# A page's result products issued ahead of the transposition of h, in a paged mixture-of-experts kernel

## The chip, the core and the metric

The kernel runs on one core of one Trainium2 chip. The metric is device time in microseconds (us) of one execution; the times below are of repeated runs of the same program.

## The reference

Two layers follow each other over 10000 rows of 512 features: a graph layer (three 512x512 products, a sum of messages over 5000 edges, a gate) and a mixture of eight small experts, of which each row uses the best two. The change lies in the second:

```python
gate_logits = jnp.einsum('bsd,de->bse', x, Wg)
topv, topi = jax.lax.top_k(gate_logits, K)          # K = 2 of E = 8
w = jax.nn.softmax(topv, axis=-1)
gw = jnp.sum(w[..., None] * jax.nn.one_hot(topi, E, dtype=x.dtype), axis=-2)
for e in range(n_experts):
    h = silu(einsum('bsd,df->bsf', x, W[e])) * einsum('bsd,df->bsf', x, V[e])
    y = y + gw[..., e:e + 1] * einsum('bsf,fd->bsd', h, W2[e])
```

## The kernel before

The first 835 us or so compute the graph layer tile by tile, write its rows to HBM, and sort the rows into classes, one for each pair of experts. Each class is cut into pages of 128 rows. The last stage, of which this study is, walks over PAGES = 106 pages; all rows of a page use the same two experts.

Every engine has its program written out by hand, in order, and semaphores tie the programs together. An engine never passes over an instruction that waits. For page s the steps are:

- GpSimd gathers the page's rows from HBM into page_x (load_page, line 767), up to six pages ahead.
- TensorE transposes them, four 128x128 pieces (page_transpose, line 1420, by ident). **T** below.
- ScalarE copies the transposed page to pageT_hi (line 959), VectorE subtracts it from the original to get pageT_lo (page_low, line 987): two parts carry float32 precision through the rounded type.
- TensorE makes both experts' hidden products, twelve of 256 columns (hidden_products, line 1573). **Z** below. The experts' weights are addressed by a register.
- ScalarE takes the silu (line 965), VectorE makes h from two products (hidden, line 1380).
- TensorE transposes h, two pieces (h_transpose, line 1581). **H** below.
- ScalarE copies it to hT (hT_high, line 971), VectorE corrects the lower half (hT_low, line 987, tile hT).
- TensorE makes the result, four products of 512 columns (experts_out, line 1589). **Y** below. It starts with a wait for hT_lo.
- VectorE adds page_x and writes page_out (page_sum, line 1395), and GpSimd scatters it to HBM (line 780).

The registers that pick a page's experts are loaded for two pages at a time: pairs_of, on every even s, a TENSOR_LOAD of six registers at line 1562 on TensorE's sequencer. It stands right behind the hidden products of page s + 1.

ScalarE's and VectorE's loops run with offsets of their own, and the change doesn't touch them:

```python
for s in range(PAGES):        # ScalarE
    page_high(s + 2)
    gate_of_hidden(s + 1)
    hT_high(s)
for s in range(PAGES):        # VectorE
    page_low(s + 2)
    hidden(s + 1)
    hT_low(s)
    if s > 0:
        page_sum(s - 1)
```

The TensorE program with these functions:

Of the kernel before, what the change touches and what calls it, by code (L numbers as in the profile page):

```python
# [32 lines left out]
def after(eng, sem, count):  # L33
    if count > 0:
        eng.wait_ge(sem, count)


def gnn_experts_kernel(nc, x, xT, src_rows, src_cols, dst_cols, val_cols, w1, w2, w3, b1, b2, b3,
# [58 lines left out]
    with ExitStack() as ctx:  # L97
# [1313 lines left out]
        def _(pe):  # L1411
# [138 lines left out]
            def page_transpose(s):  # L1550
                if s < PAGES:
                    pe.wait_ge(page_ld[s % PAGE_RING], 16 * (s // PAGE_RING + 1))
                    after(pe, pageT_lo, s - 1)
                    transposed(p_pageT[s % 2], page_x[s % PAGE_RING]).then_inc(pageT_ps, 1)
# [3 lines left out]
            def pairs_of(s):  # L1558

                n = min(2, PAGES - s)  # L1560
                regs = pair_regs[s // 2 % 2][0:3 * n]
                pe.reg_load(regs, pair_i[0:1, s:s + n, 0:3])
                values = [pe.snap(reg, min_val=0, max_val=last) for reg, last in zip(regs, (NE - 1, NE - 1, ENTRIES - 2) * n)]
                return {s + i: values[3 * i:3 * i + 3] for i in range(n)}

            def hidden_products(s, pair):

                pe.wait_ge(pageT_lo, s + 1)
                after(pe, h_rdy, 2 * (s - 1))
                hi, lo = pageT[s % 2]  # L1570
                for c in range(C):
                    for n, (rows, b) in enumerate(((hi, 0), (hi, 1), (lo, 0))):
                        done = nc.tensor.matmul(by_expert(s), rows[:, c, :], wVt[:, bass.ds(pair[2], 2), c, b, :],  # L1573
                                                start=c + n == 0, stop=c + n == C + 1)
                done.then_inc(z_ps, 1)

            def h_transpose(s):
                pe.wait_ge(h_rdy, 2 * s + 2)
                after(pe, hT_lo, s - 1)
                for e in range(2):  # L1580
                    done = nc.tensor.transpose(p_hT[s % 2][:, e * P:(e + 1) * P],  # L1581
                                               h[s % 2][:, e, :, :].rearrange("p a f -> p (a f)"), ident[:, :])
                done.then_inc(hT_ps, 1)

            def experts_out(s, pair):
                pe.wait_ge(hT_lo, s + 1)
                after(pe, out_rdy, s - 1)
                for n, (e, b) in enumerate(((0, 0), (0, 1), (1, 0), (1, 1))):
                    done = nc.tensor.matmul(p_y[s % 2][:, :], hT[s % 2][:, e, :],  # L1589
                                            wOp[b][:, bass.ds(pair[e], 1), :].rearrange("p a d -> p (a d)"),  # L1590
                                            start=n == 0, stop=n == 3)
                done.then_inc(y_ps, 1)
# [16 lines left out]
            for s in range(PAGES):  # L1609
                page_transpose(s + 2)  # L1610
                if s + 1 < PAGES:
                    hidden_products(s + 1, pairs[s + 1])
                    if s % 2 == 0 and s + 2 < PAGES:
                        pairs.update(pairs_of(s + 2))
                h_transpose(s)
                if s > 0:
                    experts_out(s - 1, pairs.pop(s - 1))
            experts_out(PAGES - 1, pairs[PAGES - 1])


# [48 lines left out]
```

## Time and profile before

| | |
|---|---|
| median of 3 runs | 1203.17 us (1201.99 to 1203.47) |
| the profiled execution's own time | 1199.2 us |
| its span (first to last instruction) | 1197.4 us |
| TensorE busy in the span | 1075.9 us (90%) |
| VectorE, ScalarE, GpSimd busy | 75%, 46%, 69% |
| mean granted TensorE clock | 0.954 |
| stretch of the page stage at steady pace | 870 to 1180 us |

The span is 1.8 us shorter than the execution's own time. Times in the rows are from the span's start. A matmul's end is modelled by the profiler, its start is recorded, so distances between starts are what counts. [...]

### The profile page before, as it was taken

Reading aid. Unit: us, or ns where it says so; the run is one execution under the profiler, and the core shown is the slowest. Engines: PE = TensorE matmul, PEld = TensorE weight load, DVE = VectorE, ACT = ScalarE, POOL = GpSimd, SP = SyncE. Lnnn points to the kernel's source line nnn. Section 1 sums busy time; section 2 is a strip of 40 time slices with the busy share of each in tenths; the row PEclk is TensorE's granted clock in tenths of the full one; section 3 lists DMA queues with packets and bytes.
Section 4 is the critical chain, followed back from the end, with each engine's and each line's share of the span. In section 5 each row is a group of like instructions: output and inputs, shape, how many; then the busy total and the mean of one; then the engine's idle time right before and its main releaser. Section 6 shows DMA issues by size and latency. Waiting matters only on the chain. (4 is left out here: it accounts for less than half of the span.)

```text
span 1197.4 us, 21741 instructions
## 1 busy us (share of the span) xinstructions
PE 1075.9 (90%) x6065; PEld 914.6 (76%) x6065; DVE 899.6 (75%) x2098; ACT 545.2 (46%) x1317; POOL 832.2 (69%) x1035
## 2 busy tenths in 40 slices
PE   4798989999999899998989999983699999999995
PEld 2687877777777678876878788773589898888895
DVE  6567678888887398888888878783377777777774
ACT  2333333333334266566555566566544444444342
POOL 1867377777666567987889888897366666666663
PEclk9899899999999989999999999995699999999998
DMA  8999967677766777777677776740244444444300
GB/s 300 334 384 375 321 142 160 157 167 168 163 159 132 211 242 232 210 215 231 198 202 218 218 216 200 213 157 19 86 136 149 148 143 153 148 156 148 117 23 1
DMA packets 108530, 220.13 MB, mean 184 GB/s; under 512 B 19586, under 2 KB 24706, under 8 KB 108416
## 3 DMA queue, kind: packets, MB, share of 16 engines
q1 hardware_dynamic: 79520, 155.95, 40.0%
q0 software_dynamic: 28896, 62.79, 20.8%
q8 instruction: 55, 0.90, 0.3%
q14 instruction: 59, 0.48, 0.1%
HBM read 129.79 MB, written 103.05 MB: 194 GB/s over the span
## 5 line engine op out<-in xcount | busy, mean ns | idle before, releaser
L1415 PE MATMUL bank<-w_hi,xT_hi 128*128 128x512 f32 x624 | 260.5, 417 | 24.6 <-DVE gate_in L1058 19.7
L1415 PE MATMUL bank<-w_hi,xT_lo 128*128 128x512 f32 x624 | 249.8, 400 | 0.0
L1415 PE MATMUL bank<-w_lo,xT_hi 128*128 128x512 f32 x624 | 248.8, 399 | 0.0
L780 POOL DMA_INDIRECT out_rows<-page_out,row_of x106 | 107.5, 1014 | 92.9 <-DVE page_out L1395 50.4
L1573 PE MATMUL bank<-wV_trail,pageT_hi 128*128 x848 | 167.2, 294 | 0.2 <-DVE pageT_lo L987 0.2
L1415 PEld LDWEIGHTS bank<-w_hi,xT_hi 128*128 128x128 f32 x624 | 121.3, 194 | 51.6 <-DVE gate_in L1058 23.4
L1415 PEld LDWEIGHTS bank<-w_hi,xT_lo 128*128 128x128 f32 x624 | 120.5, 193 | 27.5
L1415 PEld LDWEIGHTS bank<-w_lo,xT_hi 128*128 128x128 f32 x624 | 121.8, 195 | 24.0 <-issue 0.8
L767 POOL DMA_INDIRECT page_x<-out_rows,row_of x106 | 108.2, 1021 | 41.8 <-issue 40.1
L1573 PEld LDWEIGHTS bank<-wV_trail,pageT_hi 128*128 128x128 f32 x848 | 131.7, 191 | 0.7 <-issue 0.6
L629 POOL DMA_INDIRECT agg<-messages_out,target x40 | 64.7, 1618 | 88.2 <-DVE target L1166 53.9
L1573 PE MATMUL bank<-wV_trail,pageT_lo 128*128 x424 | 120.2, 284 | 0.0
L959 ACT ACTIVATE pageT_hi<-bank 128x512 fp32r<-128x512 f32 x106 | 63.4, 598 | 104.7 <-PE bank L1420 104.7
L1380 DVE SCALAR_TENSOR_TENSOR h<-bank,share_rs,silu 128x128 f32<-128x128 f32 x212 | 64.6, 346 | 56.8 <-ACT silu L965 56.3
L987 DVE TENSOR_TENSOR xT_lo<-xT_in,xT_hi 128x512 fp32r<-128x512 f32 x79 | 69.3, 878 | 44.0 <-ACT xT_hi L809 43.6
L731 POOL DMA_INDIRECT slots<-meta,slot_i x79 | 85.6, 1084 | 23.3 <-issue 20.4
L824 ACT ACTIVATE base_gate<-gate_in 128x512 f32<-128x512 f32 x79 | 49.7, 629 | 111.3 <-DVE gate_in L1058 111.2
L583 POOL TENSOR_TENSOR a_rs<-a_ve,minus_half 128x1 f32<-128x1 f32 x79 | 52.0, 658 | 62.1 <-ACT a_ve L815 47.9
L1589 PE MATMUL bank<-wO_hi,hT 128*128 x212 | 93.1, 439 | 0.1
L1498 PEld LDWEIGHTS bank<-wg_c,x1T 128*128 128x128 f32 x632 | 79.3, 199 | 14.9 <-ACT x1T L900 12.6
L1498 PE MATMUL bank<-wg_c,x1T 128*128 128x8 f32 x632 | 78.0, 258 | 6.8 <-ACT x1T L900 6.5
L987 DVE TENSOR_TENSOR pageT_lo<-bank,pageT_hi 128x512 fp32r<-128x512 f32 x106 | 73.3, 692 | 14.2 <-ACT pageT_hi L959 11.9
(194 smaller groups left out, 2715.8 us busy)
## 6 DMA issues: line engine op xcount, KB each, us to landing
agg<-b_all SPq DMA_DIRECT2D x20, 1024.0 KB, 6.8
xT_in<-in_xT SPq DMA_DIRECT2D x79, 256.0 KB, 4.2
x_in<-in_x SPq DMA_DIRECT2D x79, 256.0 KB, 3.6
agg_in<-agg SPq DMA_DIRECT2D x79, 256.0 KB, 4.5
out_rows<-x SPq DMA_DIRECT2D x79, 256.0 KB, 5.3
lead_rows<-base_gate SPq DMA_DIRECT2D x35, 512.0 KB, 4.0
lead_in<-lead_rows SPq DMA_DIRECT2D x35, 512.0 KB, 5.7
slots<-page_meta SPq DMA_DIRECT2D x1, 4480.0 KB, 23.0
```

Of the source, the lines that this page charges most:

```text
L583: nc.gpsimd.tensor_tensor(a_rs[t % 2][:, :], a_ve[t % 2][:, :], minus_half[:, 0:1], ALU.pow).then_inc(a_rstd, 1)
L629: pool.indirect_dma_start(out=agg, out_offset=bass.IndirectOffsetOnAxis(ap=target[:, k:k + 1], axis=0), in_=edge_msg[k % EDGE_SLOTS], in_o ...
L731: pool.indirect_dma_start(out=slots, out_offset=bass.IndirectOffsetOnAxis(ap=slot_i[:, q, j:j + 1], axis=0), in_=meta[:, q, j, :], in_offs ...
L767: pool.indirect_dma_start(out=page_x[s % PAGE_RING][:, :], out_offset=None, in_=out, in_offset=bass.IndirectOffsetOnAxis(ap=row_of[:, s:s ...
L780: pool.indirect_dma_start(out=out, out_offset=bass.IndirectOffsetOnAxis(ap=row_of[:, s:s + 1], axis=0), in_=page_out[s % 3][:, :], in_offs ...
L959: nc.scalar.activation(pageT[s % 2][0][:, :, :], chunked(p_pageT[s % 2]), ACT.Copy).then_inc(pageT_hi, 1)
L987: nc.vector.tensor_tensor(out, whole, f32(high), ALU.subtract).then_inc(done, 1)
L1380: nc.vector.scalar_tensor_tensor(h[q][:, e, :, :], by_expert(s)[:, e, FE:].unsqueeze(1).to_broadcast([P, 2, FE]), share_rs[:, e, s:s + 1], ...
L1415: last = nc.tensor.matmul(ps, a[:, c, :], b[:, c, :], start=n == 0, stop=n == len(terms) - 1)
L1498: last = nc.tensor.matmul(p_lg[:, j * NE:(j + 1) * NE], x1T[b % 2][:, c, :], wg_c[:, c, :], start=c == 0, stop=c == C - 1)
L1573: done = nc.tensor.matmul(by_expert(s), rows[:, c, :], wVt[:, bass.ds(pair[2], 2), c, b, :], start=c + n == 0, stop=c + n == C + 1)
L1589: done = nc.tensor.matmul(p_y[s % 2][:, :], hT[s % 2][:, e, :], wOp[b][:, bass.ds(pair[e], 1), :].rearrange("p a d -> p (a d)"), start=n = ...
```

## The change

In TensorE's loop over the pages, experts_out of the page before now comes ahead of h_transpose of this page:

```diff
                 page_transpose(s + 2)
                 if s + 1 < PAGES:
                     hidden_products(s + 1, pairs[s + 1])
                     if s % 2 == 0 and s + 2 < PAGES:
                         pairs.update(pairs_of(s + 2))
-                h_transpose(s)
                 if s > 0:
                     experts_out(s - 1, pairs.pop(s - 1))
+                h_transpose(s)
             experts_out(PAGES - 1, pairs[PAGES - 1])
```

Nothing is added or removed, and the programs of the other engines stay word for word the same. On TensorE, this is a turn of an even page s before the change, behind the last hidden product (L1589 ISA and REGISTER_ALU are register instructions of experts_out's addresses; x4 stands for four in a row):

```order
L1562 TENSOR_LOAD pair_i
L1563 ISA
L1581 MATMUL bank<-ident,h 128x128 x2
L1589 ISA
L1589 MATMUL bank<-wO_hi,hT 128x512
L1589 REGISTER_ALU
L1589 MATMUL bank<-wO_lo,hT 128x512
L1589 ISA
L1589 MATMUL bank<-wO_hi,hT 128x512
L1589 REGISTER_ALU
L1589 MATMUL bank<-wO_lo,hT 128x512
L1420 MATMUL bank<-ident,page_x 128x128 x4
```

And the same place in the changed kernel:

```order
L1562 TENSOR_LOAD pair_i
L1563 ISA
L1589 ISA
L1589 MATMUL bank<-wO_hi,hT 128x512
L1589 REGISTER_ALU
L1589 MATMUL bank<-wO_lo,hT 128x512
L1589 ISA
L1589 MATMUL bank<-wO_hi,hT 128x512
L1589 REGISTER_ALU
L1589 MATMUL bank<-wO_lo,hT 128x512
L1581 MATMUL bank<-ident,h 128x128 x2
L1420 MATMUL bank<-ident,page_x 128x128 x4
```

The transposition of h now stands directly ahead of the next page's transposition, and experts_out directly behind the register load. The end of TensorE's program in the changed kernel, from the transposition of h of page 104 on:

```order
L1581 MATMUL bank<-ident,h 128x128 x2
L1589 ISA
L1589 MATMUL bank<-wO_hi,hT 128x512
L1589 REGISTER_ALU
L1589 MATMUL bank<-wO_lo,hT 128x512
L1589 ISA
L1589 MATMUL bank<-wO_hi,hT 128x512
L1589 REGISTER_ALU
L1589 MATMUL bank<-wO_lo,hT 128x512
L1581 MATMUL bank<-ident,h 128x128 x2
L1589 ISA
```

Before the change both transpositions of h (pages 104 and 105) had another page's result products between them and their own; now each page's result products follow directly on its own transposition of h there.

## Rows read from the trace of the kernel before

**Rows 1.** The page, busy time of TensorE, and the clock in 40 slices.

```profile
PE 1075.9 (90%) x6065; PEld 914.6 (76%) x6065; DVE 899.6 (75%) x2098; ACT 545.2 (46%) x1317; POOL 832.2 (69%) x1035
...
PEclk9899899999999989999999999995699999999998
```

**Rows 2.** Waits in the page stage, 868 to 1180: who <- for whom: us, times, longest.

```profile
DVE h L1380 <- ACT silu L965: 51.3, 99, 0.5
...
PEld bank L1581 <- issue: 7.0, 23, 0.4
```

**Rows 3.** The chain of work that ended last: start us, us, what.

```profile
873.74 1.44 PE bank L1573 x12
...
1005.14 1.44 PE bank L1573 x12
...
1008.64 1.44 PE bank L1573 x12
...
1011.68 1.44 PE bank L1573 x12
...
1162.18 1.44 PE bank L1573 x12
```

**Rows 4.** Groups on PE, 873.45 to 1161.9 us: count, busy us, mean ns.

```profile
L1573 PE MATMUL bank<-wV_trail,pageT_hi 128*128 x736 | 144.1, 293 | 0.0
```

**Rows 5.** Timeline of one page and what follows: start us, us, engine, line.

```profile
1001.50 0.60 PE L1420 MATMUL bank<-ident,page_x 128*128 128x128 f32 x4
...
1002.05 0.69 DVE L1395 TENSOR_TENSOR page_out<-bank,page_x 128x512 f32<-128x512 f32 x1
1002.14 0.60 ACT L959 ACTIVATE pageT_hi<-bank 128x512 fp32r<-128x512 f32 x1 [0.95 <-PE bank L1420]
...
1002.77 0.69 DVE L987 TENSOR_TENSOR pageT_lo<-bank,pageT_hi 128x512 fp32r<-128x512 f32 x1
...
1003.38 0.38 PE L1581 MATMUL bank<-ident,h 128*128 128x128 f32 x2
...
1003.52 0.48 PE L1589 MATMUL bank<-wO_hi,hT 128*128 x1
...
1003.85 0.38 ACT L971 ACTIVATE hT<-bank 128x256 fp32r<-128x256 f32 x1
1003.99 0.61 DVE L1380 SCALAR_TENSOR_TENSOR h<-bank,share_rs,silu 128x128 f32<-128x128 f32 x2 [0.52 <-ACT silu L965]
...
1004.54 0.60 PE L1420 MATMUL bank<-ident,page_x 128*128 128x128 f32 x4
1004.62 0.43 DVE L987 TENSOR_TENSOR hT<-bank,hT 64x256 fp32r<-64x256 f32 x1
...
1006.67 0.20 PEld L1581 LDWEIGHTS bank<-ident,h 128*128 128x128 f32 x2 [0.30 <-issue]
...
1007.02 0.49 PE L1589 MATMUL bank<-wO_hi,hT 128*128 x1
...
1007.35 0.39 PE L1589 MATMUL bank<-wO_lo,hT 128*128 x1
```

**Rows 6.** Line 1573, 1003.2 to 1005: sequencer instructions, ns, first and last start.

```profile
L1573 PEldq FUSED_REGOPS  x8: 46/46/46, 1003.5 to 1004.4; - x8
```

**Rows 7.** Line 1562, whole span, then three single ones: ns min/median/max.

```profile
L1562 PEldq TENSOR_LOAD <-pair_i x53: 815/1202/1864, 831.2 to 1173.8; - x53
...
L1562 PEldq TENSOR_LOAD <-pair_i x1: 1789/1789/1789, 1004.6 to 1004.6; - x1
...
L1562 PEldq TENSOR_LOAD <-pair_i x1: 1135/1135/1135, 1011.0 to 1011.0; - x1
...
L1562 PEldq TENSOR_LOAD <-pair_i x1: 1470/1470/1470, 1029.7 to 1029.7; - x1
```

**Rows 8.** Timeline of the end: last hidden product, last sum.

```profile
1181.08 0.28 PE L1573 MATMUL bank<-wV_trail,pageT_lo 128*128 x1
...
1185.50 0.69 DVE L1395 TENSOR_TENSOR page_out<-bank,page_x 128x512 f32<-128x512 f32 x1 [0.49 <-PE bank L1589]
```

## The prediction

> **What bounds the kernel now.** I began with the page: TensorE is busy 90% of the span, more than any other engine, and its clock is at or near full but for two slices [rows 1]. The change touches the last stage alone, so I went to its chain of waits and its timeline. There the chain is TensorE's own work, page after page. Hidden products (Z) start at 1005.14, 1008.64 and 1011.68 [rows 3]: pages take 3.04 us, and one took 3.50. From 873.74 to 1162.18 lie 92 pages (736 hidden products of the high part, eight a page [rows 4]), 288.4 us. At 3.03 us each they would take 278.8. So 9.7 us are lost in pages like the long one, and the waits name the place: 23 times a weight load of L1581, the transposition of h (H), sat idle until "issue" [rows 2]. The reader is to see two things: inside a normal page TensorE has no gap, and the stage's only recurring gap is ahead of H.
>
> What is this "issue"? TensorE's sequencer loads registers there. One load of registers begins at 1004.56 (the row rounds to 1004.6) and takes 1.79 us [rows 7], so it ends at 1006.35, and the held H weight load starts at 1006.67, 0.32 us later [rows 5]. The next one takes 1.14 us and ends in time. They range from 0.82 to 1.86 us, median 1.20 [rows 7]; read one by one they alternate, about 1.8 and about 1.1 us, with some at 1.47 and 0.82.
>
> And what sets when a register load begins? The sequencer stands at the first register instruction of line 1573 until pageT_lo of that page is there: VectorE ends it at 1002.77 + 0.69 = 1003.46, and the eight register instructions go from 1003.5 to 1004.4 [rows 5, 6]. The register load is behind them, at 1004.56, 1.10 us after pageT_lo's end. So the gap depends on VectorE: **whatever makes page_low later makes each register load later**, although Z itself, which starts over a us later, doesn't wait.
>
> **A normal page, measured from its first page transposition matmul (1001.50 [rows 5]).** Page transpositions T 0 to 0.44, Z to 1.88 (H starts at 1003.38), H 0.22, Y 0.94, together 3.04. VectorE: hT_low of the page before at 0.09, page_sum 0.55, page_low 1.27 to 1.96, idle 0.52 for the silu, h at 2.49, hT_low at 3.12. VectorE's chain hangs on Z's end (by the silu), and hT_low starts only when h is done, well after ScalarE's copy of hT, which started at 2.35.
>
> **The steps of the change.**
>
> 1. *TensorE's work.* The same 22 matmuls a page in another order. Distances between starts hide no cost of switching: T, H and Z matmuls follow at even distances, and where Y's kind meets H's, Y's first start comes 0.14 after H's first where two H starts are 0.11 apart: 0.03 is all that differs. Bound from both sides: 0 to 0.03 us a page saved 0 to 3 us in all. I take 0.
>
> 2. *H moves behind Y, 0.94 us later, and VectorE follows.* H's last matmul now starts 0.11 ahead of the next T and ends at 0.16 (four transpositions span 0.60 and two 0.38, so they start 0.11 apart and the last one lasts 0.27). ScalarE copies hT from 0.19 to 0.57. hT_low runs 0.60 to 1.03, page_sum 1.05 to 1.74, page_low 1.76 to 2.45, by the durations of [rows 5]. Before, page_low ended at 1.96. It is **0.49 to 0.50 us later**. Of VectorE's idle 0.52 ahead of h almost all is used up, and h is still in time (silu-bound), so the delay doesn't grow from page to page. The products that need these results are still covered: Z needs pageT_lo at 3.47 and has it at 2.45; Y needs hT_lo at 1.88 and has it at 1.03. The waits that H and T have of their own (h, page_x, free banks) are older by a page or more. ScalarE's hT copy ends at 0.57 and its pageT_hi copy starts at 0.64, so this fits as well, with 0.07 to spare. GpSimd's scatters and gathers shift with page_sum and have five pages of room. Cost by itself: nothing.
>
> 3. *Register loads begin 0.50 later, at 2.45 + 1.10 = 3.55, which is 0.52 in the next page.* Behind them stands Y now. From the load's end to the held weight load were 0.32 us for H; Y has one more register instruction and wait to pass: at least 0.32, at most the 0.67 until Y's first matmul in the page that had H ahead (1007.02 - 1006.35). I take 0.44, nearer to H's. Y's second matmul then comes about 0.34 behind that weight load (after a held start the first two Y matmuls are 0.33 apart, 1007.02 and 1007.35 [rows 5]), where unheld it stands at 1.88 + 0.23 = 2.11. For a load of d us the gap is 0.52 + d + 0.44 + 0.34 - 2.11 = d - 0.81.
>  - Those that already stall (23, about 1.80): 0.99, where the long page above shows 0.47. **+0.50 x 23 = 11.5 us.**
>  - Those of about 1.12 (some 19 of the other 29): 0.31, before 0. **+0.3 x 19 = 5.7 us.**
>  - Three of 1.47 that didn't hold H: 0.66. **+2.0 us.** Those of 0.82, some seven: 0.
>
>  Sum 19.2 us.
>
> 4. *The end.* Now H and Y of the same page follow each other with nothing between. From the last Z start at 1181.08 [rows 8]: Y of page 103 from 1181.20, H(104) ends 1182.52, its copy and hT_low end 1183.39, Y(104) from 1183.54, H(105) ends 1184.95, hT_low 1185.82, Y(105) from 1185.97, and the last page_sum starts at about 1187.2, where it was 1185.50 [rows 8]. **+1.7 us**, and the scatter behind it goes with it. At the start the first page has no Y to pass: nothing.
>
> The sum is 20.9 us; against switching's 0 to 3 us I round to 20.5. Made against the profiled execution it is 1199.2 + 20.5 = 1219.7 us. That execution is 4 us under the median of the runs, so I forecast 1203.2 + 20.5 = **1223.7 us**. If the way to Y's weight load is 0.32 instead of 0.44, the sum is 5.4 us less (45 loads); if it is 0.67, 10 us more. A page_low that shifts 0.1 less or more than I have it moves it by 4.5.
>
> [...]
>
> **The rivals.**
>
> - *The delay is absorbed*: page_low ends where it ended, since VectorE has 0.52 us of idle a page [rows 2, 5] and uses it. Then only the end costs: 1203.2 + 1.7 = 1204.9. It needs hT_low to start no later than 0.1 after T, and by step 2 it starts at 0.60. The idle lies behind page_low in VectorE's order, so it can take up what comes after it, not before. 10%.
> - *Register loads get shorter*: they come in 1.47 and 0.82 us too, about 0.33 under the two common durations, so something else on the chip adds 0.33 to most. If in its later place a load misses that, gaps are 0.66 and 0: (0.66 - 0.46) x 23 + 2.0 + 1.7 = 8 us, 1211.5. Against it: GpSimd's transfers hang on page_sum, which shifts by the same 0.50, so their meeting stays. 13%.
> - *The clock falls*: a gap of 1 us every twelve may bring the granted clock below the full one that the stage has now [rows 1]. At half clock TensorE's work takes twice as long, so a tenth of the 310 us stage at that level costs about 30 x 0.5 = 15 us more: 1239. It decides when the stage shows a clock under 1.00. 6%.
> - *Faster*: switching between the two matmul kinds costs more than starts show, and the two switches saved a page outweigh: 3 us, with the first rival's absorbed delay, gives 1201.9. 4%.
>
> **How the numbers follow.** The likeliest case holds 67%, by itself 1216 to 1231. Two runs of this kernel can be told apart from about 0.2%, 2.4 us. The range takes in the rival of the shorter loads and the longer way to Y: 1210 to 1232 holds the 67 and the 13. Slower is the forecast, the short loads, the clock and a part of the absorbed case; same is most of the absorbed case, 8%; faster 4%.
>
> **What would show it.** The waits in the page stage: PEld of L1589 <- issue, some 45 times, up to about 1 us, and none on L1581. The timeline: hT_low begins some 0.6 us after the page's first transposition and waits for ScalarE; page_low ends about 2.45 after it; register loads begin 0.5 into a page. The chain: pages of 3.03, about 4.0 and about 3.3 us. The end: the last page_sum 6.1 us behind the last Z, not 4.4. I am wrong if page_low doesn't move, if register loads start elsewhere, or if normal pages stop taking 3.03.

## The result and the profile after

The changed kernel is slower: 1216.82 us (median of 3 runs, 1216.06 to 1217.75) against 1203.17, a ratio of 1.013 (95% interval 1.0102 to 1.0158). That is +13.7 us, inside the range and under the 1223.7 that I named.

Its profiled execution has a span of 1216.0 us, where the kernel before had 1197.4. Of the 18.6 us between them, 3.2 lie ahead of the page stage (its first weight load for a page comes at 852.8 instead of 849.6 us), where the two programs are the same; they are a difference of executions (of the runs below with the changed order, old_end has that load at 850.6 and sum_first at 852.5). The page stage itself, from that load to the end of the last page_sum, takes 352.0 instead of 336.6 us: **+15.4**.

The waits of the page stage in the changed kernel, 868 to 1199 us:

```profile
DVE hT L987 <- ACT hT L971: 80.8, 102, 2.1
...
PEld bank L1589 <- issue: 22.5, 29, 1.4
...
DVE h L1380 <- ACT silu L965: 0.5, 2, 0.3
```

In the trace of the kernel before, the rows named PE are 6065 MATMUL and those named PEld 6065 LDWEIGHTS, and [rows 1] counts no others as busy: the 848 FUSED_REGOPS of line 1573, the 572 EVENT_SEMAPHORE of line 35 and the 53 TENSOR_LOAD of line 1562 are rows of PEldq, TensorE's sequencer.

Against [rows 2] the reader sees both steps of the theory. VectorE's idle time, 51.3 us of waits for the silu ahead of h, is gone from there and stands ahead of hT_low instead, on every page (80.8 us, since the longer gaps are in it too). And TensorE's weight loads no longer stand still ahead of L1581 (23 times, 7.0 us) but ahead of L1589, 29 times, 22.5 us.

One page and its gap, in the timeline, with the two sequencer rows of that place:

```profile
1001.79 0.60 PE L1420 MATMUL bank<-ident,page_x 128*128 128x128 f32 x4
1001.99 0.39 ACT L971 ACTIVATE hT<-bank 128x256 fp32r<-128x256 f32 x1 [0.77 <-PE bank L1581]
1002.41 0.43 DVE L987 TENSOR_TENSOR hT<-bank,hT 64x256 fp32r<-64x256 f32 x1 [0.55 <-ACT hT L971]
...
1002.87 0.69 DVE L1395 TENSOR_TENSOR page_out<-bank,page_x 128x512 f32<-128x512 f32 x1
1003.48 0.68 DVE L987 TENSOR_TENSOR pageT_lo<-bank,pageT_hi 128x512 fp32r<-128x512 f32 x1
...
1004.41 0.19 PEld L1589 LDWEIGHTS bank<-wO_hi,hT 128*128 128x128 f32 x1 [0.78 <-issue]
1004.41 0.50 PE L1589 MATMUL bank<-wO_hi,hT 128*128 x1 [0.58 <-issue]
```

```profile
L1562 PEldq TENSOR_LOAD <-pair_i x53: 813/1065/1865, 834.7 to 1191.1; - x53
...
L1562 PEldq TENSOR_LOAD <-pair_i x1: 1749/1749/1749, 1002.2 to 1002.2; - x1
...
L1562 PEldq TENSOR_LOAD <-pair_i x1: 817/817/817, 1009.1 to 1009.1; - x1
```

From the page's first transposition (1001.79): hT_low at 0.62, page_sum 1.08, page_low ends at 2.37. In [rows 5] those were 0.09, 0.55 and 1.96. The register load begins at 1002.21 (the row rounds to 1002.2), 0.4 us into the page, where it was at the page's start, and ends at 1003.96; Y's held weight load follows 0.45 us later.

The chain shows pages of 3.87, 3.02 and 3.02 us here (hidden products x12 to hidden products x12), and 92 pages, which took 288.4 us in [rows 3], now take 301.0 (877.56 to 1178.60):

```profile
877.56 1.44 PE bank L1573 x12
...
1002.39 1.44 PE bank L1573 x12
1003.83 0.58 issue
1004.41 1.20 PE bank L1589 x4
...
1006.26 1.43 PE bank L1573 x12
...
1009.28 1.44 PE bank L1573 x12
...
1012.30 1.45 PE bank L1573 x12
...
1178.60 1.44 PE bank L1573 x12
```

The clock is not in it: 1.00 in the whole stage, as before. The kernel before comes first, the changed one second:

```profile
870.50:1180.00 309.50, 306.57 (x2179) 278.53 (x2177) 239.15 (x495) 125.23 (x297) 199.36 (x196) 1.00 0.39 127
...
870.50:1195.00 324.50, 307.70 (x2188) 279.70 (x2187) 230.92 (x497) 134.55 (x299) 201.00 (x198) 1.00 0.38 123
```

(The rows are of the windows: stretch, its length, busy us of PE, PEld, DVE, ACT and POOL, the granted clock, DMA's share, GB/s.)

And the end, where each page's products follow on its own transposition of h:

```profile
1197.95 0.28 PE L1573 MATMUL bank<-wV_trail,pageT_lo 128*128 x1
...
1200.41 0.49 PE L1589 MATMUL bank<-wO_hi,hT 128*128 x1 [1.03 <-DVE hT L987]
...
1202.85 0.49 PE L1589 MATMUL bank<-wO_hi,hT 128*128 x1 [1.02 <-DVE hT L987]
...
1204.15 0.69 DVE L1395 TENSOR_TENSOR page_out<-bank,page_x 128x512 f32<-128x512 f32 x1 [0.72 <-PE bank L1589]
```

The last page_sum begins 6.2 us behind the last hidden product, against 4.4 in [rows 8]. Two waits of one microsecond each, for hT_low, are new.

### The profile page after: what moved, and what is told of

The parts are those of the page before. It is cut to its first block and busy times, and to the rows that moved or that the text cites. A ratio compares the mean times of both kernels' runs of the same rounds, so it can differ in the third digit from the quotient of the medians.

```text
span 1216.0 us, 21741 instructions
## 1 busy us (share of the span) xinstructions
PE 1081.4 (89%) x6065; PEld 920.4 (76%) x6065; DVE 888.6 (73%) x2098; ACT 555.3 (46%) x1317; POOL 833.1 (69%) x1035
## 3 DMA queue, kind: packets, MB, share of 16 engines
q0 software_dynamic: 28896, 62.79, 20.5%
## 5 line engine op out<-in xcount | busy, mean ns | idle before, releaser
L1415 PE MATMUL bank<-w_hi,xT_hi 128*128 128x512 f32 x624 | 260.4, 417 | 24.3 <-DVE gate_in L1058 20.5
L1415 PEld LDWEIGHTS bank<-w_hi,xT_hi 128*128 128x128 f32 x624 | 121.8, 195 | 51.3 <-DVE gate_in L1058 23.7
L987 DVE TENSOR_TENSOR hT<-bank,hT 64x256 fp32r<-64x256 f32 x106 | 45.3, 428 | 83.3 <-ACT hT L971 83.3
L1589 PE MATMUL bank<-wO_hi,hT 128*128 x212 | 86.6, 408 | 18.8 <-issue 16.8
L1498 PEld LDWEIGHTS bank<-wg_c,x1T 128*128 128x128 f32 x632 | 79.3, 199 | 14.6 <-ACT x1T L900 12.3
L971 ACT ACTIVATE hT<-bank 128x256 fp32r<-128x256 f32 x106 | 40.7, 384 | 107.5 <-PE bank L1581 107.5
L1589 PE MATMUL bank<-wO_lo,hT 128*128 x212 | 83.9, 396 | 0.0
```

Of the source, the lines that this page charges most:

```text
L987: nc.vector.tensor_tensor(out, whole, f32(high), ALU.subtract).then_inc(done, 1)
L1415: last = nc.tensor.matmul(ps, a[:, c, :], b[:, c, :], start=n == 0, stop=n == len(terms) - 1)
L1498: last = nc.tensor.matmul(p_lg[:, j * NE:(j + 1) * NE], x1T[b % 2][:, c, :], wg_c[:, c, :], start=c == 0, stop=c == C - 1)
```

## Experiments

Timed ratios are against the kernel before on the same chip, with their 95% intervals. Excess below is what the pages of the stage take over 3.03 us each, summed over the trace from the fifth page on, without the last: 10.0 us in the kernel before, 23.6 in the changed one.

**sum_first: VectorE's part undone, TensorE's order kept.**

```diff
                 hidden(s + 1)
-                hT_low(s)
                 if s > 0:
                     page_sum(s - 1)
+                hT_low(s)
```

> The changed kernel with one more change, on VectorE: in its loop over the pages page_sum(s - 1) comes ahead of hT_low(s). TensorE's order stays that of the changed kernel. Theory (the loss comes by way of VectorE: the low part of the next page ends 0.5 us later, so each register load starts 0.5 us later and opens a longer gap ahead of the result products): page_sum can now run while ScalarE still copies hT, so the low part should end about 1.95 us after the page's first transposition instead of 2.4, register loads should start near the page's start, and the gaps should fall from about 0.9 to about 0.4 to 0.5 us. Only the end of the program (1.7 us) is left: 0 to 4 us over the kernel before, so 9 to 14 us under the changed one. Rival (the order on TensorE itself costs: result products that follow directly on the register load, or h's transposition beside the page's): VectorE's order changes nothing of that, and the time stays 11 to 16 us over the kernel before.

Measured: 1204.43 against 1201.62 us, 1.0027 (1.0013 to 1.0041): +0.27%, where the changed kernel has +1.3%. Its timeline:

```profile
1003.07 0.60 PE L1420 MATMUL bank<-ident,page_x 128*128 128x128 f32 x4
1003.12 0.69 DVE L1395 TENSOR_TENSOR page_out<-bank,page_x 128x512 f32<-128x512 f32 x1
1003.84 0.43 DVE L987 TENSOR_TENSOR hT<-bank,hT 64x256 fp32r<-64x256 f32 x1
1004.33 0.69 DVE L987 TENSOR_TENSOR pageT_lo<-bank,pageT_hi 128x512 fp32r<-128x512 f32 x1
...
1005.54 0.61 DVE L1380 SCALAR_TENSOR_TENSOR h<-bank,share_rs,silu 128x128 f32<-128x128 f32 x2 [0.52 <-ACT silu L965]
```

The low part ends 1.95 us after the page's first transposition, and VectorE's 0.52 us are back in their old place. The excess is 12.6 us. TensorE's order is that of the changed kernel to the last instruction, so the rival, that this order costs 11 us or more by itself, falls. The gaps are about 0.6 us, a little over what I expected: Y's longer way from the register load to its first weight load stays (by estimate 0.13 in each of 22 gaps, 2.9 us, where the excess is 2.6 over the kernel before).

**late_low: the same delay without the change.**

```diff
                 hidden(s + 1)
+                after(dve, idle_done, s)
+                idle_in = codes[:, :].unsqueeze(1).to_broadcast([P, 3 * GROUP, NCLS])
+                nc.vector.tensor_tensor(earlier_of[:, :, :, :].rearrange("p a g c -> p (a g) c"),
+                                        idle_in, idle_in, ALU.add).then_inc(idle_done, 1)
                 hT_low(s)
```

> The kernel before, TensorE's order untouched, with one idle VectorE operation a page (336 columns, an estimate of 0.4 us from the 0.43 us of the 256 columns of hT_low) ahead of hT_low(s); it computes nothing that is used. It makes hT_low, page_sum and the next page's low part about 0.4 us later, as the change does. Theory: register loads start 0.4 us later, the gaps ahead of h's transposition grow from about 0.45 to about 0.85 us, 9 to 12 us over the kernel before, with no change of TensorE's order at all. VectorE's own work still fits (2.4 + 0.4 us of 3.03). Rival (the loss belongs to TensorE's order): VectorE's idle time takes the 0.4 us and the time stays within 2 us of the kernel before.

Measured: 1207.96 against 1201.62 us, 1.0055 (1.0036 to 1.0074), so +6.6 us where I expected 9 to 12. The operation took more than estimated, 0.50 us, and yet the low part came only 0.30 us later (lines move by a few in this kernel):

```profile
1003.80 0.50 DVE L1408 TENSOR_TENSOR earlier_of<-codes 128x336 fp32r<-128x336 f32 x1
1003.82 0.60 PE L1424 MATMUL bank<-ident,page_x 128*128 128x128 f32 x4
1004.33 0.43 DVE L988 TENSOR_TENSOR hT<-bank,hT 64x256 fp32r<-64x256 f32 x1
1004.79 0.69 DVE L1396 TENSOR_TENSOR page_out<-bank,page_x 128x512 f32<-128x512 f32 x1
1005.40 0.68 DVE L988 TENSOR_TENSOR pageT_lo<-bank,pageT_hi 128x512 fp32r<-128x512 f32 x1
```

It ends at 2.26 instead of 1.96. In [rows 5] the low part starts 0.72 us after page_out, once ScalarE's copy has ended (1002.14 + 0.60); here it starts 0.61 after page_out, so about 0.1 of the delay was absorbed, and hT_low, which began at 0.09, begins at 0.51. With 0.30 in place of 0.41 in the changed kernel, the excess is 17.8 us: 7.8 more than before, with TensorE's order untouched. A delay of VectorE's alone makes the loss, and about in proportion: 0.30 us give 0.34 in each of 23 gaps.

**after_one and before_one: registers loaded for one page at a time.**

```diff
-                    if s % 2 == 0 and s + 2 < PAGES:
+                    if s + 2 < PAGES:
                         pairs.update(pairs_of(s + 2))
...
-                n = min(2, PAGES - s)
-                regs = pair_regs[s // 2 % 2][0:3 * n]
+                n = 1
+                regs = pair_regs[s // 2 % 2][3 * (s % 2):3 * (s % 2) + 3]
```

> The changed kernel with the registers loaded for one page at a time, on every page (three registers instead of six on every second page). Theory: a load of three registers takes about half (0.4 to 0.9 us), starts 0.52 us into the page and is done at 0.9 to 1.45; the result products need it by about 1.4 (1.88 less the 0.44 to the weight load). So nearly all gaps go and what is left against the kernel before is its gain of 9 to 10 us less 1.7 us at the end: 5 to 8 us under the kernel before. Rival (the result products' wait for hT_lo, or the order itself, costs without the loads): normal pages don't change and the time stays 10 us or more above. If a load has a large fixed part (0.7 us and more for three registers), every page shows a gap and the time is above the changed kernel's.

> The kernel before with the registers loaded for one page at a time, on every page. Theory: the load starts at the page's start, takes 0.4 to 0.9 us and is hidden behind the hidden products, so the 23 gaps ahead of h's transposition are gone: 9 to 10 us under the kernel before, near 1193. Rival (those gaps have another cause, such as the fetch of instructions): the gaps stay and the time is that of the kernel before.

Measured: after_one 1217.82 us, 1.0142 (1.0119 to 1.0165); before_one 1202.71 us, 1.0001 (0.9987 to 1.0016). Both of my numbers missed. Three registers don't take half the time of six; line 1562 over the span, of after_one and of before_one:

```profile
L1562 PEldq TENSOR_LOAD <-pair_i x106: 763/1052/1182, 830.6 to 1192.6; - x106
```

```profile
L1562 PEldq TENSOR_LOAD <-pair_i x106: 763/854/1133, 834.4 to 1181.0; - x106
```

The shortest load of three is 0.76 us, of six 0.81: three more registers add 0.05. So nearly all of a short load is a fixed part, and loading on every page pays it twice as often. (The long kind of six, 1.47 us and more, has no counterpart: no load of three took over 1.18.) In after_one the changed kernel's 29 gaps turned into 72 of 0.27 on average (19.7 us); in before_one gaps ahead of L1581 all but vanished from the waits (9 times, 2.0 us), but pages of 3.1 to 3.3 us took their place, and the excess is 11.0 where the kernel before has 10.0. There the load didn't begin at the page's start, as expected, but 0.6 to 0.8 us into it, 1.7 to 2.1 after pageT_lo's end instead of 1.1: with a load on every page the sequencer comes to line 1573 when the low part is long there, so the wait no longer sets when the load begins. The branch of the expectation that named a fixed part of 0.7 us and more holds for the place of the loss; that the time is above the changed kernel's isn't shown, as the intervals overlap.

**old_end: the last two pages in the old order.**

```diff
+                if s >= PAGES - 2:
+                    h_transpose(s)
                 if s > 0:
                     experts_out(s - 1, pairs.pop(s - 1))
-                h_transpose(s)
+                if s < PAGES - 2:
+                    h_transpose(s)
```

> The changed kernel, with the last two pages (104 and 105) in the old order: h's transposition ahead of the page before's result products. Theory (1.6 to 1.7 us of the loss are the program's end, where each page's result products now follow directly on its own transposition of h): the last page_sum begins 4.4 us behind the last hidden product again instead of 6.1, so the time is 1.7 us under the changed kernel, 10 to 14 us over the kernel before. Rival (the end costs nothing since the last scatters queue on GpSimd anyway): the last scatter starts no earlier.

Measured: 1213.16 against 1199.31 us, 1.012 (1.0103 to 1.0137). The interval overlaps that of the changed kernel, so the timed runs can't show 1.7 us. The trace can: the last page_sum begins 4.4 us behind the last hidden product (1198.29 and 1193.88 us), not 6.2. That the end costs 1.8 us of the trace is shown; that it costs as much in the timed runs is not.

**before_early and after_early: the register load ahead of the hidden products.**

```diff
                 if s + 1 < PAGES:
-                    hidden_products(s + 1, pairs[s + 1])
                     if s % 2 == 0 and s + 2 < PAGES:
                         pairs.update(pairs_of(s + 2))
+                    hidden_products(s + 1, pairs[s + 1])
```

> The kernel before with one move on TensorE: the register load (pairs_of) stands ahead of the hidden products of page s + 1 instead of behind them. There the sequencer would otherwise stand and wait for the page's low part. Theory (the gaps come from where the load stands behind that wait): the load begins about 0.7 us before the low part is there, the gap ahead of h's transposition goes, and only a long load (1.8 us) still holds up the hidden products by 0 to 0.2 us: 6 to 10 us under the kernel before. Rival (loads of this length cost TensorE their overhang wherever they stand): the time stays within 2 us of the kernel before.

> The changed kernel with the register load ahead of the hidden products of page s + 1. Theory: VectorE's low part ends 0.5 us later than in the kernel before, but so does the sequencer's way to this load (the result products wait for hT_lo until 1.03 us into the page), so long loads hold the hidden products up by 0.3 to 0.7 us and short ones by none: 2 to 8 us over the kernel before, 5 to 12 us under the changed kernel. Rival (the order of result products and transposition itself costs): the time stays that of the changed kernel, 13 us over.

Measured: before_early 1191.88 against 1199.31 us, 0.9949 (0.9932 to 0.9966), and in a second set of runs the same kernel, early_again, 1192.02 against 1199.88 us, 0.9938 (0.9921 to 0.9955).

> The kernel before with the register load ahead of the hidden products, once more, in more rounds, as the version that beats both: 0.4 to 0.7% (5 to 8 us) under the kernel before. The trace of its first run had all but two pages at 3.03 us.

This version beats both kernels, the one before by 7 to 8 us. The chain has no recurring gap left; its excess is 2.2 us, of two pages near 900 us (3.46 and 3.82) and one near 1030 (4.19), where a page's rows come late. In between it is even:

```profile
1002.17 1.44 PE bank L1573 x12
...
1005.20 1.44 PE bank L1573 x12
...
1008.23 1.44 PE bank L1573 x12
...
1011.25 1.44 PE bank L1573 x12
```

after_early took 1204.51 us, 1.0039 (1.0023 to 1.0055): most of the changed kernel's loss is gone, with its order of products and VectorE's delay still there. What is left is a gap ahead of the hidden products in pages with a long load, 0.18 us of issue and 0.26 inside the next x12 (1.70 instead of 1.44):

```profile
993.28 1.44 PE bank L1573 x12
996.29 0.18 issue
996.47 1.70 PE bank L1573 x12
```

Pages of 3.0 and mostly 3.4 to 3.5 us, 0.45 us for each long load, as the theory had it (0.3 to 0.7).

**all_three: the changed kernel with the three repairs together** (page_sum ahead of hT_low, the old end, the early register load).

> The changed kernel with all three repairs at once: page_sum ahead of hT_low on VectorE, the last two pages in the old order, and the register load ahead of the hidden products. If each repair takes off what it did alone (about 9, 1.7 and 11 us), the sum is 8 us under the kernel before. The theory says that they don't add: in this order the way to the register load leads over the result products' wait for hT_lo, and page_sum ahead of hT_low makes hT_lo 0.2 us later (1.25 instead of 1.03 us into the page). Loads then begin 0.2 us later than in the changed kernel with the early load alone, and the gap ahead of the hidden products in pages with a long load grows from 0.45 to about 0.65 us: 3 to 8 us over the kernel before.

Measured: 1215.3 against 1199.88 us, 1.0128 (1.0105 to 1.0151): as slow as the changed kernel itself. The repairs indeed don't add; I had the sign and not the size, +15 where I named 3 to 8. The gap ahead of the hidden products is 0.95 us, not 0.65, and the missing 0.3 are in the loads. One long load each, of after_early and of all_three:

```profile
L1562 PEldq TENSOR_LOAD <-pair_i x1: 1468/1468/1468, 994.5 to 994.5; - x1
```

```profile
L1562 PEldq TENSOR_LOAD <-pair_i x1: 1822/1822/1822, 998.9 to 998.9; - x1
```

In after_early all 26 long loads take 1.47 to 1.49 us; in all_three 21 of 26 take 1.73 to 1.89. So the same load can last a third of a microsecond longer in another place.

What it meets there can be read from the same traces: GpSimd's gather (line 767). These are the gathers beside four loads: the kernel before, load at 1011.05, 1.14 us [rows 7]; the changed kernel, load at 1009.09, 0.82 us, and load at 916.28, 1.05 us (its row is below); before_early, load at 1005.78, 0.82 us.

```profile
1011.16 1.02 POOL L767 DMA_INDIRECT page_x<-out_rows,row_of  x1 [0.31 <-issue]
```

```profile
1009.59 1.02 POOL L767 DMA_INDIRECT page_x<-out_rows,row_of  x1 [0.30 <-issue]
...
916.66 1.02 POOL L767 DMA_INDIRECT page_x<-out_rows,row_of  x1 [0.31 <-issue]
...
L1562 PEldq TENSOR_LOAD <-pair_i x1: 1051/1051/1051, 916.3 to 916.3; - x1
```

```profile
1004.97 1.02 POOL L767 DMA_INDIRECT page_x<-out_rows,row_of  x1 [0.31 <-issue]
```

The gather begins 0.11, 0.50 and 0.38 us into the load, and 0.81 ahead of it. Over the loads of six registers in all traces, those with the extra are the ones that began less than about 0.6 us behind a gather's start and are still under way 0.4 behind it: some 510 of 540 fit (in the kernel before, the load at 985.9 us meets a gather and has no extra). Many of the exceptions lie at the end of the stage, where the last pages have no rows: in the kernel before the DMA engines move 1 GB/s from 1149 to 1170 us, against 117 from 1100 to 1140, the gathers are issued as before, and all loads there have their base lengths, 0.81 to 0.84 and 1.47 us. In after_early the gathers begin 0.7 us and more ahead of nearly all loads, in all_three 0.8 to 1.0 us into the long ones. This is an association, and a close one; no run moved the gathers alone.

**shift8 and one_set: why the loads alternate.** shift8 declares an unused array of eight bytes ahead of pair_i; one_set takes pair_regs[0] for every load.

> The kernel before with eight unused bytes ahead of the table pair_i, so that every register load reads from an address 8 bytes on. For a question that the loads left open: why do they alternate, about 1.1 or 0.8 us and about 1.8 or 1.5 us? If the address decides (24 bytes from a multiple of 16, or from 8 past one), long and short change places: loads at 873.2, 885.7, 898.3, now short, are long, and those at 866.8, 879.2, 891.7 short. If the registers decide (two sets in turn), nothing changes. The time stays the same in both cases.

> The kernel before with all register loads into the same six registers instead of two sets in turn (their values are copied on right behind the load, so nothing is overwritten too early). For the open question of the two kinds of load: if the second set is the slow or the fast one, all loads are now alike. All like the short kind (0.8 to 1.15 us): no gaps ahead of h's transposition, 8 to 10 us under the kernel before. All like the long kind: about 48 gaps, 8 to 11 us over. If the kinds still alternate, registers and address (the run that shifted it) are both out, and the time stays.

Measured: shift8 1199.35 us (one run, beside 1199.31 before), one_set 1200.02 against 1199.88 us, 1.001 (0.9994 to 1.0026). Nothing changed in either: in shift8 the load at 866.6 us takes 1.76 and the next, at 873.0, 1.12, as in the kernel before; one_set has its loads between 0.82 and 1.86 us, long and short in turn. The set of registers doesn't make the two kinds. Nor does the address, if the array moved the table by the eight bytes; the traces hold no addresses, so that isn't shown. What makes them stays open.

## Why the prediction was right, and where it missed

**What bounds the kernel** held in each of its parts: the stage is TensorE's, its only recurring loss is the gap behind register loads, and the load hangs on pageT_lo: of the 49 loads of the kernel before from 873 us on, 48 begin 1.04 to 1.20 us behind the end of a pageT_lo, and of the changed kernel's from 877 us on 46 of 49 begin 1.04 to 1.19 behind it. sum_first, late_low and before_early each move one link of that chain and the gaps follow.

**Step 1, TensorE's own work.** I took 0 of 0 to 3 us. Normal pages now take 3.02 and 3.01 instead of 3.03 us, which is about 1 us in all to the good, inside the bounds. The rival of a costly order is out by sum_first.

**Step 2, VectorE follows.** The low part was to be 0.49 to 0.50 us later; it is 0.41. hT_low and page_sum came where I had them (0.62 and 1.08, against 0.60 and 1.05). I placed the low part after page_sum's full end, but the two overlap by 0.08 us, which in the kernel before was hidden by the wait for ScalarE's copy. late_low shows the same slack of about 0.1.

**Step 3, the gaps.** The terms, in excess over 3.03 us a page:
- The long loads, those over 1.7 us: 11.5 us forecast. In the changed kernel 22 of them lose 21.0 us, 0.96 each, where 21 lost 9.0, 0.43 each: 12.1 more, **+0.53** each. The shift gives 0.41 of it and Y's longer way 0.13; the loads themselves are 0.03 shorter. Two of the 22, at 949.2 and 976.1 us, began 0.55 us later than the others and cost 1.5 us each; why the sequencer was late there stays open. So this term came out right while its shift was a fifth too large, which is in part luck.
- The three loads of 1.47: +2.0 forecast, and about 1.7 measured. They now open gaps, in pages that lose 0.55 to 0.75 us.
- **The short loads, +5.7 us, are the term that failed.** It was worked out with 1.12 us for some 19 of them. In the changed kernel 22 of the 26 short loads take 0.81 to 0.91 us, and at that length they open next to no gap; the other four, of 0.98 to 1.06, lose 0.12 to 0.27. Together they cost 0.9 us. The median load fell from 1.20 to 1.07 us. I had named shorter loads as a rival and set it at 13% for both kinds together, on the argument that loads and GpSimd's transfers shift by the same time. That argument was false: beside the short loads, the gather began about 0.1 us into the load and now begins about 0.5 into it, when 0.3 us of a short load are left; beside the long ones it began at 0.3 to 0.4 and now at about 0.5, well within them. So the short kind lost the extra and the long kind kept it (1.73 to 1.86).
- The way from the load's end to Y's weight load: 0.44 chosen between 0.32 and 0.67; 0.44 to 0.60 measured, 0.47 on average. The choice had no more behind it than being nearer to H's, so here too luck had a part.

**Step 4, the end.** +1.7 us; 1.8 in the trace, and gone in old_end.

So the forecast of +20.5 us is 5 above the trace's page stage (+15.4), and the short loads' term, 4.8 too large, is nearly all of that. The timed runs have 13.7; the interval reaches from 12.3 to 19.0. The range held the result because it took in the rival of the shorter loads, which came half true; the likeliest case by itself, 1216 to 1231, held it only at its edge.

**The other rivals.** VectorE's idle time did not absorb the delay, since it lay on the wrong side of it: the changed kernel's waits have it ahead of hT_low. The clock stayed at 1.00. That rival took TensorE to need twice the time at half clock; from 852 to 855 us, with 0.50 granted, the hidden products of the kernel before start 0.21 us apart, against 0.12 at 1.00, which is 1.8 times.

## What to carry to other kernels

An engine can be without a gap for lack of data and still depend on when data arrive: TensorE's sequencer stopped at the wait for pageT_lo (in 54 of the 106 pages of the kernel before, the first register instruction of line 1573 begins 0.04 us behind its end), and what stands behind the wait, here a register load of 0.8 to 1.9 us, started 1.04 to 1.20 us behind it. Look in the sequencer's rows for the instruction that issues the wait, not only in those of the matmuls. Put a slow sequencer instruction ahead of a wait that the sequencer would stand at anyway: moving the load there gained 0.5 to 0.6% here, where the exchange of two blocks behind it cost 1.3%. And ask on which side of a delay an engine's idle time lies. VectorE took its operations in the program's order in all 95 turns from 868 to 1170 us, and its idle 0.52 us ahead of h came behind page_low: with hT_low 0.53 us later in the changed kernel, page_low ended 0.41 later. With page_sum ahead of hT_low, in sum_first, page_sum began 0.05 us into the page, not at 1.08, and page_low ended at 1.95, not 2.37.

## What the runs showed of the hardware that I had not expected

- Even the shortest loads of registers from on-chip memory cost about three quarters of a microsecond: 0.76 us for three registers, 0.81 for six.
- Loads of six registers come in two kinds in strict turn, 0.81 and 1.47 us at their shortest, whichever registers they go to; loads of three, on every page, have only the one kind, 0.76 to 1.18.
- Both kinds of six last about 0.3 us longer where they are under way some 0.4 us behind the start of a GpSimd gather that moves rows. 40 of the 52 loads of the page stage have the extra in the kernel before, 28 in the changed one, 5 in before_early and none in after_early. It is an association from the traces, not tested by a run.
- The exchange saved 0.01 us a page on TensorE. The two transpositions now stand next to each other, and so do the two kinds of product, which makes two changes of kind fewer a page; that these are the reason isn't shown.
